# A planner that no longer counts code fetches: the order of one core's queues in a two-layer hybrid kernel

## Chip, cores and metric

The kernel runs on one core of one Trainium2 chip. The metric is the device time of one execution in microseconds (us), the median over runs. Engines are named PE (TensorE), DVE (VectorE), ACT (ScalarE), POOL (GpSimd) and SP (SyncE, which issues most of the DMAs).

## What is computed

```
x = x + deltanet(layernorm(x))     # 16 sequences of 512, width 256, 16 heads of 16
x = x + moe(layernorm(x))          # 16 experts, top 4, and one shared expert
x = x + attention(layernorm(x))    # causal, rms norm of q and k, rope
x = x + moe(layernorm(x))

# deltanet: one state of 16 x 16 per sequence and head, step by step
Sk = einsum('bhde,bhe->bhd', Sm, k_t);  delta = v_t - Sk
Sm = Sm + beta_t * outer(delta, k_t);   o_t = einsum('bhde,bhe->bhd', Sm, q_t)
```

The DeltaNet input is the (16, 512, 256) tensor; its recurrence runs over the sequence.

## The kernel before

The recurrence is cut into 64 chunks (`NT`) of 16 steps for 8 sequences each; two passes of 32 chunks. For each chunk PE projects q, k, v (`p_qk`, `p_v`); POOL takes the powers for norms and gates (`k_pow`); DVE scales and transposes (`k_scale`, `k_turn`); ACT and POOL make masked copies of k (`k_split`, POOL's part is `keo`, L1960, one buffer); PE multiplies keys with keys and queries in two halves (`d_pairs`, L1083); the products go to memory and come back regrouped for two chunks at once (`d_send`, `d_fetch`); DVE inverts the triangular systems row by row (`d_row`, 15 rows, two instructions each); the inverse goes out and back (`d_back`, `d_inverse`). Then comes the serial part, the chain: PE reads the state (`s_read`, L1097), DVE subtracts (`s_rest`, L1450 and L1453), PE applies the inverse (`s_solve`, L1108), ACT copies (`s_took`, L1781), PE adds to the state (`s_add`, L1122), DVE masks it (`s_new`, L1458). `d_out` (PE, L1133) and `s_rows` (DVE, L1469) finish the rows. These PE stages are made of many tiny matmuls on 32 x 32 parts: 64 matmul calls in a read, solve, add or out stage, each two matmul instructions and two weight loads, and half of that in a half of `d_pairs`. Buffers allow seven chunks in flight (`NR`): `p_qk` of chunk m waits for `d_out` of chunk m-7.

The expert layer sorts rows by expert: a group of units (a unit is 512 rows) is routed, its rows are scattered by POOL's indirect DMAs (`x_row`, `x_move`, L2010), then tiles of 128 rows go through PE (`t_turn` L1311, `t_up` L1329, `t_down` L1346) with weights loaded per tile, and POOL gathers the results (`y_gather`, L2019), which DVE sums (`y_sum`, L1719). Groups 0 to 3 belong to the first layer.

The order in which each engine finds its work is written by `stages()`, a planner that runs on the host. It keeps strands (generators); each step of a strand `put`s a stage, which then stands in the queue of every engine that it uses. In the first layer `turn_of` picks the next strand by a clock of planned times: `TAKES` holds what each stage takes on each engine, `free` when an engine is free, `t.at` when a strand's last result is ready. The list is in order of priority: chain, rows, relate, scale, project, solve, fetch, normalise, lift, then routing, the shared expert, sums, tiles and the zero fills; a tile step is forced when more than `EVERY` has passed. A stage that lies in the queues too early or too late is not repaired: engines take their queue in order and wait on semaphores. When the first layer's mixer and shared expert are done, the second layer (`second_setup` onward) interleaves the streams by counting turns and no longer uses the clock.

Before the change the planner also models code arrival. `FINE` names the five stages of tiny matmuls; each sets `arrive` to the begin of the fine stage before it plus `FETCH` = 3.6, and a strand that yields `DENSE` is not able before `arrive`. A set `related` holds `k_split` of chunk m back until both halves of `d_pairs` of chunk m-1 are placed. The sums stream is set to step each `SUMS` = 1.5 us, from PE's planned time.

Of the kernel before, what the change touches and what calls it, by code (L numbers as in the profile page):

```python
# [41 lines left out]
TANH = 12  # L42

LIGHT = 0.35
DENSE = 0.36
FINE = ("s_read", "s_solve", "s_add", "d_out", "d_pairs")
HOP, SLACK, EVERY, SUMS, FETCH = 0.25, 0.6, 2.7, 1.5, 3.6
LOADS = 3.2
TAKES = {
    "ln_stat": [("DVE", 1.1)], "ln_rstd": [("POOL", 1.7)], "ln_norm": [("ACT", 1.2)], "ln_turn": [("PE", 0.5)],  # L50
# [24 lines left out]
class Eng:  # L75


    def __init__(self, e):
        self.e, self.seen = e, {}
# [33 lines left out]
class Strand:  # L113


    def __init__(self, gen):
        self.gen, self.done, self.result, self.credit, self.at, self.dense = gen, False, None, 0.0, 0.0, False

    def step(self):
        if not self.done:  # L120
# [30 lines left out]
def stages():  # L151
# [4 lines left out]
    free, moment, hop = Counter(), [0.0], [HOP]  # L156

    def put(*stage):
        order.append(stage)
        if stage[0][:2] in ("t_", "y_"):  # L160
            moment[0] = free["PE"]
        if stage[0] in FINE:
            begins.append(max(free["PE"], moment[0], arrive[0]))
            arrive[0] = max(arrive[0], begins[-2]) + FETCH
        for engine, us in TAKES.get(stage[0], ()):
            begin = moment[0] if engine == "DMA" else max(free[engine], moment[0])
            moment[0] = free[engine] = begin + us
        moment[0] += hop[0]

    done, paced, arrive, begins = {}, [0.0], [0.0], [0.0, 0.0]  # L170

    def mark(*key):
        done[key] = moment[0]

    def ready(*key):
        return done.get(key, free["PE"] + 1.0) <= free["PE"]

    def turn_of(strands):

        now = free["PE"]  # L180
        live = [t for t in strands if not t.done]
        able = [t for t in live if t.at <= now and (t is not solving or free["DVE"] <= now)]
        able = [t for t in able if not t.dense or now >= arrive[0]]
        t = able[0] if able else min(live, key=lambda t: max(t.at, arrive[0]) if t.dense else t.at)
        if streams[1] in able and now - paced[0] > EVERY:
            t, paced[0] = streams[1], now
        free["PE"] = max(now, t.at, arrive[0] if t.dense else 0.0)
        moment[0], n = t.at, len(order)
        hop[0] = HOP if t is strands[0] else SLACK
        t.dense = t.step() == DENSE  # L190
        if len(order) == n:
            t.at = free["PE"] + 0.2
        elif t is streams[1]:
            t.at = free["PE"]
        elif t is streams[2]:
            t.at = free["PE"] + SUMS
        else:
            t.at = moment[0]

# [6 lines left out]
    def normed(src, ready, n, slots, keep=None):  # L206
# [3 lines left out]
        for j in range(0, n, 2):  # L210
            nth["st"] += 4
            put("ln_stat", src, ready, j, si, sf, nth["st"])
            yield LIGHT
        nth["rs"] += 4
        rs = nth["rs"]
        put("ln_rstd", si, n, nth["st"], rs, keep)
        yield LIGHT
        yield LIGHT
# [26 lines left out]
    pblk, pT = Slots([0, 1]), Slots([0, 1])  # L245
    added, chained = {}, set()

    blocks, split, related = deque(), set(), set()

    def normalise():  # L250
        for n in range(NT // 2):
# [34 lines left out]
    def scale():  # L286
        for m in range(NT):
            while not ready("square", m):
                yield LIGHT
            put("k_pow", m)  # L290
            yield LIGHT
            put("k_scale", m)
            yield LIGHT
            put("k_turn", m)
            yield LIGHT
            while m > 0 and m - 1 not in related:
                yield LIGHT
            put("k_split", m)
            split.add(m)
            mark("split", m)  # L300
            yield LIGHT

    def relate():
        for m in range(NT):
            while not ready("split", m):
                yield LIGHT
            for half in range(2):
                yield DENSE
                mi, mf = yield from misc.take()
                put("d_pairs", m, half, mi, mf)  # L310
                if half:
                    related.add(m)
                yield LIGHT
                put("d_keep", m, half, mi)
                misc.give(mi, "ae", 2 * m + half + 1)
                yield LIGHT
            put("d_send", m)
            mark("sent", m)
            yield LIGHT
# [28 lines left out]
    def chain():  # L348
        for m in range(NT):
            while not ready("inverse", m) or (m >= 24 and m // 4 - 6 not in scattered):  # L350
                yield LIGHT
            if m % 32 == 0:
                put("s_zero", m)
            yield DENSE
            ai, af = yield from misc.take()
            put("s_read", m, ai, af)
            yield LIGHT
            put("s_rest", m, ai)
            yield DENSE
            while m >= 2 and m - 2 not in chained:  # L360
                yield LIGHT
            ui, uf = yield from misc.take()
            put("s_solve", m, ui, uf)
            yield LIGHT
            put("s_took", m, ui)
            misc.give(ui, "ue", m + 1)
            yield DENSE
            outs.append((m, ai))
            mark("took", m)
            if m % 32 < 31:  # L370
                put("s_add", m)
                yield LIGHT
                put("s_new", m)
            yield LIGHT
# [3 lines left out]
    def rows():  # L378
        for m in range(NT):
            while not ready("took", m):  # L380
                yield LIGHT
            while m == 20 and not zeros.done:
                yield LIGHT
            m, ai = outs.popleft()
            yield DENSE
            put("d_out", m, ai)
            chained.add(m)
            yield LIGHT
            put("s_rows", m, ai)
            misc.give(ai, "od", m + 1)  # L390
            placed.add(m)
            mark("rows", m)
            yield LIGHT
# [284 lines left out]
    def heads():  # L678
        for g in range(NG):
            for b in range(UNIT0[g], UNIT0[g + 1]):  # L680
                while b >= NB and b - NB not in attended:
                    yield LIGHT
                while b < NB and b not in risen:
                    yield LIGHT
                yield from head(b)
            while g >= 2 and g - 2 not in summed:
                yield LIGHT
            yield from route(g)
            for J in range(ROWS0[g], ROWS0[g + 1]):
                put("x_row", g, J)  # L690
                yield SCATTER if J < 48 else LIGHT
                while not zeros.done:
                    yield LIGHT
                put("x_move", g, J)
                if J % 4 == 3:
                    scattered.add(J // 4)
                yield SCATTER if J < 48 else LIGHT
                if 64 <= J < 4 * (NU - GROUPS[-1]):
                    for _ in range(SPACE):
                        yield LIGHT  # L700
            filled.add(g)
# [57 lines left out]
    def sums():  # L759
        for g in range(NG):  # L760
            while g not in worked:
                yield LIGHT
            yield LIGHT
            yield LIGHT
            first, last = 4 * ROWS0[g], 4 * ROWS0[g + 1]
            for y in range(first, first + 3):
                put("y_gather", g, y)
                yield LIGHT
            for y in range(first, last):
                J, k = y // 4, y % 4  # L770
                if k == 0:
                    put("y_in", g, J)
                    yield LIGHT
                if y + 3 < last:
                    put("y_gather", g, y + 3)
                if k == 1 and J > ROWS0[g]:
                    put("y_store", J - 1)
                    added_up.add(J - 1)
                yield LIGHT
                put("y_sum", g, J, k)  # L780
            yield LIGHT
            put("y_store", ROWS0[g + 1] - 1)
            added_up.add(ROWS0[g + 1] - 1)
            summed.add(g)
# [12 lines left out]
    streams = [Strand(heads()), Strand(tiles()), Strand(sums())]  # L797
# [6 lines left out]
    fine = [Strand(rows()), Strand(relate())]  # L804
# [3 lines left out]
    while not all(t.done for t in main):  # L808
        turn_of(main + rest)
    while not both.done:  # L810
        turn_of(rest)
# [61 lines left out]
def build(nc, T, out):  # L873
# [152 lines left out]
    def heads(v):  # L1026
        return v.rearrange("p (s e) -> p s e", e=16)

    order = stages()
    flips = sum(1 for stage in order if stage[0] == "t_flip")  # L1030
    s = Sems(nc)
# [1196 lines left out]
```

## Time and profile before

| | us |
|---|---|
| median of 3 runs | 5059.8 |
| lowest and highest | 5052.7, 5060.58 |
| profiled execution | 5052.7 |
| its span, first to last instruction | 5051.5 |
| PE busy in the span | 3728.0 (74%) |
| DVE, POOL, ACT busy | 2500.8, 2069.5, 1986.9 |

The span is one execution; the first layer with its planned order ends at about 2440 us of it, the attention of the second at about 4545 us. "Busy" counts instructions alone; an idle time is put down to the engine whose semaphore came last, or to "issue" when nothing that the profile shows was waited for.

### The profile page before, as it was taken

Reading aid. Unit: us, or ns where it says so; the run is one execution under the profiler, and the core shown is the slowest. Engines: PE = TensorE matmul, PEld = TensorE weight load, DVE = VectorE, ACT = ScalarE, POOL = GpSimd, SP = SyncE. Lnnn points to the kernel's source line nnn. Section 1 sums busy time; section 2 is a strip of 40 time slices with the busy share of each in tenths; the row PEclk is TensorE's granted clock in tenths of the full one; section 3 lists DMA queues with packets and bytes.
Section 4 is the critical chain, followed back from the end, with each engine's and each line's share of the span. In section 5 each row is a group of like instructions: output and inputs, shape, how many; then the busy total and the mean of one; then the engine's idle time right before and its main releaser. Section 6 shows DMA issues by size and latency. Waiting matters only on the chain.

```text
span 5051.5 us, 149262 instructions
## 1 busy us (share of the span) xinstructions
PE 3728.0 (74%) x59853; PEld 2731.3 (54%) x59853; DVE 2500.8 (50%) x7106; ACT 1986.9 (39%) x4956; POOL 2069.5 (41%) x3064
## 2 busy tenths in 40 slices
PE   5767767874478765678568887688878887888685
PEld 3555546763356643467436664466556664566564
DVE  4444434334333244333547665676647763667243
ACT  2212113330123310133446664566646664666343
POOL 5433454115651156510553115731243326333554
PEclk7777767886679966689789998899979998999898
DMA  4333224653336623256434332343334443345565
GB/s 122 82 87 78 59 69 122 163 145 89 90 103 165 172 77 99 62 156 174 136 104 138 104 99 77 103 132 99 105 111 125 138 120 115 91 138 154 183 202 173
DMA packets 697354, 601.36 MB, mean 119 GB/s; under 512 B 337121, under 2 KB 576993, under 8 KB 696033
## 3 DMA queue, kind: packets, MB, share of 16 engines
q1 hardware_dynamic: 647520, 457.54, 32.4%
q0 software_dynamic: 49152, 134.28, 8.2%
q8 instruction: 483, 7.91, 0.7%
q14 instruction: 199, 1.62, 0.1%
HBM read 359.93 MB, written 231.60 MB: 117 GB/s over the span
## 4 chain that ended last, share of the span: by engine, by line
PE 47%; issue 17%; DVE 13%; POOL 10%; ACT 6%; DMA 3%; SPq 2%; another core or an unknown queue 2%; DVEq 0%; ACTq 0%; POOLq 0%
PE psum L1329 8%; PE psum L1346 4%; POOL xbuck L2010 4%; PE psum L1072 3%; PE psum L1176 3%; DVE region L1546 2%; PE psum L1122 2%; PE psum L1108 2%; PE psum L1083 2%; POOL region L1946 2%; PE psum L1311 2%; PE psum L1133 2%; PE psum L1229 2%; PE psum L1097 2%
## 5 line engine op out<-in xcount | busy, mean ns | idle before, releaser
L2019 POOL DMA_INDIRECT yg<-ybuck,words x512 | 507.0, 990 | 544.5 <-DVE acc L1719 320.7
L1329 PE MATMUL psum<-xgT,w 128*128 128x128 f32 x4256 | 634.1, 296 | 125.3 <-DMA w<-in_w13T 54.7
L1329 PEld LDWEIGHTS psum<-xgT,w 128*128 128x128 f32 x4256 | 569.7, 207 | 168.2 <-issue 135.4
L2010 POOL DMA_INDIRECT xbuck<-srow,words x512 | 510.8, 998 | 155.2 <-issue 139.5
L1546 DVE TENSOR_REDUCE region<-psum 128x1 f32<-128x384 f32 (+3 forms) x704 | 419.4, 633 | 157.4 <-PE psum L1201 147.9
L1991 POOL TENSOR_SCALAR_AFFINE_SELECT region<-region 128x128 f32<-128x128 f32 x1024 | 288.2, 302 | 483.7 <-ACT region L1849 471.6
L1849 ACT ACTIVATE region<-psum 128x512 f32<-128x512 f32 (+3 forms) x1024 | 390.5, 455 | 184.5 <-PE psum L1218 171.2
L1346 PE MATMUL psum<-w_w2T,hid 128*128 x1064 | 362.0, 424 | 94.0 <-DVE hid L1709 68.9
L1880 ACT ACTIVATE xgT<-psum 128x256 f32<-128x256 f32 x647 | 247.4, 383 | 377.4 <-PE psum L1311 300.1
L1719 DVE SCALAR_TENSOR_TENSOR acc<-yg,words,acc 128x256 f32<-128x256 f32 x512 | 257.3, 503 | 226.7 <-DMA yg<-ybuck,words 142.3
L1946 POOL TENSOR_TENSOR region<-region 128x32 f32<-128x32 f32 x64 | 349.0, 5453 | 17.7 <-DVE region L1397 12.9
L1356 DVE SCALAR_TENSOR_TENSOR sil<-sil,psum 128x128 f32<-128x128 f32 (+1 forms) x419 | 123.5, 295 | 429.6 <-ACT sil L1895 321.0
L1218 PE MATMUL psum<-region 128*128 128x512 bf16 (+3 forms) x1024 | 270.0, 318 | 56.7 <-ACT region L1842 21.3
L1108 PE MATMUL psum<-region 32*32 32x16 f32 x8192 | 141.0, 194 | 228.9 <-issue 129.1
L1703 DVE TENSOR_TENSOR hid<-sil,psum 128x128 f32<-128x128 f32 x268 | 76.6, 286 | 456.7 <-ACT sil L1893 365.0
L1229 PE MATMUL psum<-region 128*32 128x512 f32 (+3 forms) x2048 | 228.9, 478 | 72.5 <-POOL region L1991 60.5
L1311 PE MATMUL psum<-w_ident,xg 128*128 128x128 f32 x1294 | 264.3, 289 | 12.0 <-DMA xg<-xbuck 7.2
L1198 PE MATMUL psum<-region 96*128 96x128 bf16 (+3 forms) x1024 | 256.8, 315 | 20.6 <-DVE region L1546 7.5
L1108 PEld LDWEIGHTS psum<-region 32*32 32x32 f32 x8192 | 117.6, 124 | 256.7 <-issue 151.9
L1901 ACT ACTIVATE yrow<-psum 128x256 f32<-128x256 f32 x647 | 248.4, 384 | 19.1 <-PE psum L1346 11.3
L1346 PEld LDWEIGHTS psum<-w_w2T,hid 128*128 128x128 f32 x1064 | 176.4, 202 | 133.8 <-issue 126.7
L1083 PE MATMUL psum<-region 32*32 32x64 f32 x8192 | 181.3, 239 | 84.6 <-POOL region L1960 44.4
(229 smaller groups left out, 7722.5 us busy)
## 6 DMA issues: line engine op xcount, KB each, us to landing
w<-in_w13T SPq DMA_DIRECT2D x532, 256.0 KB
xg<-xbuck SPq DMA_DIRECT2D x647, 128.0 KB
ybuck<-yrow SPq DMA_DIRECT2D x647, 128.0 KB
xbuck<-x SPq DMA_DIRECT2D x40, 512.0 KB, 4.1
pairs<-region SPq DMA_DIRECT2D x64, 256.0 KB
region<-pairs SPq DMA_DIRECT2D x512, 16.0 KB
inverse<-region SPq DMA_DIRECT2D x32, 256.0 KB
region<-inverse SPq DMA_DIRECT2D x512, 16.0 KB
```

Source lines behind the costliest of these rows:

```text
L1083: o = e.matmul(psum[p, mi, h % 8 * 64:h % 8 * 64 + 64], keo[p, h % 2, h // 2 * 32:h // 2 * 32 + 32], kqT[m % NR][p, :, h // 2, :], start=T ...
L1108: o = e.matmul(psum[p, mi, h * 16:h * 16 + 16], inv[m % NR][p, h, :], restT[p, h * 16:h * 16 + 16], start=True, stop=True, skip_group_chec ...
L1229: o = e.matmul(psum[32 * a:32 * a + 32, 6, kt * 128:SEQ], vb[:, kt, k % 4 * 4 + a, :], P[w % 16][:, 0:n], start=(kt == 0), stop=(kt == NQ ...
L1311: o = e.transpose(psum[:, mi, k * 128:(k + 1) * 128], xg[I % 5][:, k * 128:(k + 1) * 128], ident[:, :])
L1329: o = e.matmul(psum[:, mi, half], w13[I % 3][:, k, half], xgT[I % 2][:, k, :], start=(k == 0), stop=(k == 1), skip_group_check=True)
L1346: o = e.matmul(psum[:, mi, 0:D], hid[hi][:, 0:128] if f is None else hidT[f % 2], w2T[:, bass.ds(expert.pop(I), 1), :].rearrange("p a b -> ...
L1546: e.tensor_reduce(mx[:, qt, h0:h0 + nh], psum[:, mi, 0:nh * n].rearrange("p (h n) -> p h n", h=nh), AX.X, ALU.max).then_inc(s["mx"], 1)
L1849: e.activation(P[w % 16][:, 0:n], psum[:, mi, 0:n], ACT.Exp, scale=HD ** -0.5).then_inc(s["we"], 1)
L1946: e.tensor_tensor(flat, flat, half32, ALU.pow).then_inc(s["pw"], 1)
L1991: e.affine_select(P[w % 16][:, 0:128], P[w % 16][:, 0:128], pattern=[[1, 128]], compare_op=ALU.is_ge, fill=0.0, base=0, channel_multiplier ...
L2010: e.indirect_dma_start(xbuck[g % 2], bass.IndirectOffsetOnAxis(ap=posu[g % 2][:, J - ROWS0[g], k:k + 1], axis=0), srow[J % 2], None).then_ ...
L2019: e.indirect_dma_start(yg[y % 5], None, ybuck[g % 2][0:TILES_OF[g] * 128, :], bass.IndirectOffsetOnAxis(ap=posu[g % 2][:, j, k:k + 1], axi ...
```

## The change

The planner drops `DENSE`, `arrive`, `begins`, `FETCH`, `SUMS` and `related`. In their place stands `latest`, the last stage placed on PE: directly behind a fine stage the strands in `fine` (rows and relate) are passed over if any other strand is able; the chain is not. The sums stream gets its next time from its own last planned result, and only the `t_` stages, no longer the `y_` stages, begin at PE's planned time. All stages, their instructions, buffers and semaphores stay as they are; their order in the queues may differ.

```diff
--- before.py
+++ after.py
@@ -42,9 +42,8 @@
 TANH = 12
 
 LIGHT = 0.35
-DENSE = 0.36
 FINE = ("s_read", "s_solve", "s_add", "d_out", "d_pairs")
-HOP, SLACK, EVERY, SUMS, FETCH = 0.25, 0.6, 2.7, 1.5, 3.6
+HOP, SLACK, EVERY = 0.25, 0.6, 2.7
 LOADS = 3.2
 TAKES = {
     "ln_stat": [("DVE", 1.1)], "ln_rstd": [("POOL", 1.7)], "ln_norm": [("ACT", 1.2)], "ln_turn": [("PE", 0.5)],
@@ -114,7 +113,7 @@
 
 
     def __init__(self, gen):
-        self.gen, self.done, self.result, self.credit, self.at, self.dense = gen, False, None, 0.0, 0.0, False
+        self.gen, self.done, self.result, self.credit, self.at = gen, False, None, 0.0, 0.0
 
     def step(self):
         if not self.done:
@@ -157,17 +156,16 @@
 
     def put(*stage):
         order.append(stage)
-        if stage[0][:2] in ("t_", "y_"):
+        if stage[0].startswith("t_"):
             moment[0] = free["PE"]
-        if stage[0] in FINE:
-            begins.append(max(free["PE"], moment[0], arrive[0]))
-            arrive[0] = max(arrive[0], begins[-2]) + FETCH
+        if TAKES.get(stage[0], [("", 0)])[0][0] == "PE":
+            latest[0] = stage[0]
         for engine, us in TAKES.get(stage[0], ()):
             begin = moment[0] if engine == "DMA" else max(free[engine], moment[0])
             moment[0] = free[engine] = begin + us
         moment[0] += hop[0]
 
-    done, paced, arrive, begins = {}, [0.0], [0.0], [0.0, 0.0]
+    done, paced, latest = {}, [0.0], [""]
 
     def mark(*key):
         done[key] = moment[0]
@@ -180,20 +178,19 @@
         now = free["PE"]
         live = [t for t in strands if not t.done]
         able = [t for t in live if t.at <= now and (t is not solving or free["DVE"] <= now)]
-        able = [t for t in able if not t.dense or now >= arrive[0]]
-        t = able[0] if able else min(live, key=lambda t: max(t.at, arrive[0]) if t.dense else t.at)
+        if latest[0] in FINE:
+            able = [t for t in able if t not in fine] or able
+        t = able[0] if able else min(live, key=lambda t: t.at)
         if streams[1] in able and now - paced[0] > EVERY:
             t, paced[0] = streams[1], now
-        free["PE"] = max(now, t.at, arrive[0] if t.dense else 0.0)
+        free["PE"] = max(now, t.at)
         moment[0], n = t.at, len(order)
         hop[0] = HOP if t is strands[0] else SLACK
-        t.dense = t.step() == DENSE
+        t.step()
         if len(order) == n:
             t.at = free["PE"] + 0.2
         elif t is streams[1]:
             t.at = free["PE"]
-        elif t is streams[2]:
-            t.at = free["PE"] + SUMS
         else:
             t.at = moment[0]
 
@@ -245,7 +242,7 @@
     pblk, pT = Slots([0, 1]), Slots([0, 1])
     added, chained = {}, set()
 
-    blocks, split, related = deque(), set(), set()
+    blocks, split = deque(), set()
 
     def normalise():
         for n in range(NT // 2):
@@ -293,8 +290,6 @@
             yield LIGHT
             put("k_turn", m)
             yield LIGHT
-            while m > 0 and m - 1 not in related:
-                yield LIGHT
             put("k_split", m)
             split.add(m)
             mark("split", m)
@@ -305,11 +300,8 @@
             while not ready("split", m):
                 yield LIGHT
             for half in range(2):
-                yield DENSE
                 mi, mf = yield from misc.take()
                 put("d_pairs", m, half, mi, mf)
-                if half:
-                    related.add(m)
                 yield LIGHT
                 put("d_keep", m, half, mi)
                 misc.give(mi, "ae", 2 * m + half + 1)
@@ -351,12 +343,11 @@
                 yield LIGHT
             if m % 32 == 0:
                 put("s_zero", m)
-            yield DENSE
             ai, af = yield from misc.take()
             put("s_read", m, ai, af)
             yield LIGHT
             put("s_rest", m, ai)
-            yield DENSE
+            yield LIGHT
             while m >= 2 and m - 2 not in chained:
                 yield LIGHT
             ui, uf = yield from misc.take()
@@ -364,7 +355,7 @@
             yield LIGHT
             put("s_took", m, ui)
             misc.give(ui, "ue", m + 1)
-            yield DENSE
+            yield LIGHT
             outs.append((m, ai))
             mark("took", m)
             if m % 32 < 31:
@@ -382,7 +373,6 @@
             while m == 20 and not zeros.done:
                 yield LIGHT
             m, ai = outs.popleft()
-            yield DENSE
             put("d_out", m, ai)
             chained.add(m)
             yield LIGHT
```

## Rows read from the trace of the kernel before

**Rows 1.** The page: the span, and each engine's busy time.
```profile
span 5051.5 us, 149262 instructions
PE 3728.0 (74%) x59853; PEld 2731.3 (54%) x59853; DVE 2500.8 (50%) x7106; ACT 1986.9 (39%) x4956; POOL 2069.5 (41%) x3064
```

**Rows 2.** Busy time by stretch: each engine, then granted clock, DMA share, GB/s.
```profile
768.00:1118.00 350.00, 287.43 (x5731) 236.07 (x5721) 121.72 (x415) 123.16 (x370) 98.16 (x116) 0.87 0.56 151
1118.00:1500.00 382.00, 206.16 (x6445) 144.06 (x6446) 143.03 (x423) 45.94 (x125) 219.44 (x225) 0.64 0.33 89
1500.00:1790.00 290.00, 229.92 (x4450) 191.16 (x4448) 93.28 (x318) 99.76 (x304) 57.91 (x68) 0.90 0.61 165
...
2170.00:2440.00 270.00, 221.80 (x4226) 192.70 (x4218) 90.55 (x329) 93.42 (x287) 15.60 (x37) 0.92 0.62 173
2440.00:4545.00 2105.00, 1669.80 (x12113) 1153.03 (x12114) 1316.88 (x3429) 1206.37 (x2681) 866.56 (x1711) 0.90 0.37 112
4545.00:5052.00 507.00, 366.04 (x2074) 277.26 (x2072) 225.14 (x662) 218.62 (x682) 240.50 (x305) 0.88 0.58 178
```

**Rows 3.** By stretch, the read stage (L1097) alone: matmuls and weight loads.
```profile
768.00:1118.00 350.00, 8.94 (x768) 8.15 (x768) 0.87 0.56 151
...
1500.00:1790.00 290.00, 6.85 (x640) 6.11 (x640) 0.90 0.61 165
...
2170.00:2440.00 270.00, 6.84 (x640) 6.17 (x640) 0.92 0.62 173
```

**Rows 4.** PE's groups, 0 to 2450 us: busy, mean ns, idle before, releasers.
```profile
L1083 PE MATMUL psum<-region 32*32 32x64 f32 x8192 | 181.3, 239 | 84.6 <-POOL region L1960 44.4 <-issue 40.0
...
L1108 PE MATMUL psum<-region 32*32 32x16 f32 x8192 | 141.0, 194 | 228.9 <-issue 129.1 <-DVE region L1453 70.9 <-DVE region L1450 28.4
L1122 PE MATMUL psum<-region 32*32 32x32 f32 x7936 | 135.7, 224 | 108.1 <-issue 82.2 <-ACT region L1781 25.8
...
L1133 PE MATMUL psum<-region 32*32 32x32 f32 x8192 | 121.6, 217 | 71.6 <-issue 71.5
L1097 PE MATMUL psum<-region 32*32 32x32 f32 x8192 | 115.1, 209 | 64.2 <-issue 45.8 <-DVE region L1458 15.5 <-DVE region L1445 2.8
```

**Rows 5.** Timeline of PE in a sparse stretch: start, duration, group, idle before.
```profile
341.92 1.09 PE L1083 MATMUL psum<-region 32*32 32x64 f32 x64
352.83 1.90 PE L1108 MATMUL psum<-region 32*32 32x16 f32 x128 [9.81 <-DVE region L1453]
...
362.99 1.90 PE L1108 MATMUL psum<-region 32*32 32x16 f32 x127 [1.79 <-issue]
366.62 1.93 PE L1122 MATMUL psum<-region 32*32 32x32 f32 x128 [1.73 <-issue]
370.38 1.93 PE L1133 MATMUL psum<-region 32*32 32x32 f32 x128 [1.83 <-issue]
374.40 1.01 PE L1072 MATMUL psum<-w_attn,xnT 128*128 128x512 f32 x1 [2.09 <-issue]
```

**Rows 6.** DMA queues, 352 to 376 us: packets, MB, share of 16 engines.
```profile
q8 instruction: 6, 0.10, 1.8%
```

**Rows 7.** Timeline of PE in a dense stretch, the second part of a solve stage.
```profile
1024.76 0.37 PE L1108 MATMUL psum<-region 32*32 32x16 f32 x22 [2.29 <-issue]
```

**Rows 8.** Waits of PE in the three dense stretches, in turn: us, times, longest.
```profile
PE psum L1108 <- issue: 9.4, 11, 2.3
...
PE psum L1108 <- issue: 15.8, 12, 8.7
...
PE psum L1108 <- issue: 6.4, 4, 2.6
```

**Rows 9.** Groups of POOL and of DVE, 0 to 2450 us.
```profile
L1960 POOL TENSOR_TENSOR region<-region 128x512 f32<-128x512 f32 x64 | 66.8, 1043 | 406.3 <-PE psum L1083 330.5 <-DVE region L1417 75.4
...
L1719 DVE SCALAR_TENSOR_TENSOR acc<-yg,words,acc 128x256 f32<-128x256 f32 x130 | 67.8, 522 | 88.3 <-DMA yg<-ybuck,words 63.3 <-DMA acc<-x_scratch 18.3 <-issue 4.2
```

**Rows 10.** Timeline of PE, the solve stage of chunk 34.
```profile
1218.65 1.03 PE L1108 MATMUL psum<-region 32*32 32x16 f32 x41 [28.37 <-DVE region L1450]
```

## The prediction

> **What bounds the kernel now.** I read the page first, then busy time by stretch, then the groups of TensorE (PE) instructions of the first layer, then two timelines of PE, the waits of PE, and last the groups of VectorE (DVE) and GpSimd (POOL).
>
> The profiled span is 5051.5 us and the profiled execution took 5052.7 us, 7.1 us under the median of the three runs (5059.8). PE is busy 74% of it, the most of any engine [rows 1]. Nothing of the edit touches the second layer's code: after `second_setup` the order comes from counting steps, not from the planner's clock. So the place to look is the first 2440 us. There two kinds of stretch alternate [rows 2]. In the dense ones (768 to 1118, 1500 to 1790, 2170 to 2440; 910 us) expert tiles fill PE: it is busy 287.4 + 229.9 + 221.8 = 739 us, 81%, at a granted clock of 0.87 to 0.92. In the sparse ones there are no tiles: from 1118 to 1500 PE is busy 206.2 of 382 us at 0.64, and what sets the pace is the loop of the DeltaNet chunks (project, power, pairs, fetch, inverse, read, solve, add, out), since at most seven chunks are in flight (`NR`). A read stage is 128 matmuls; those in the three dense stretches make 768 + 640 + 640 = 2048, so 16 of the 64 chunks run there and 48 in the sparse ones [rows 3].
>
> The wait that the edit is about is the one named "issue". Before the matmuls of the five fine stages (`FINE`) PE sat idle for no releaser 40.0 + 129.1 + 82.2 + 71.5 + 45.8 = 368.6 us [rows 4], 5.8 us per chunk. A burst in a sparse stretch shows its period: fine stages begin at 362.99, 366.62, 370.38, and the work after them at 374.40, so 3.6 to 4.0 us apart, though each is busy only 1.9; between them stand gaps of 1.73, 1.83 and 2.09 us, and in those 24 us the instruction queue brought six packets, one per 4 us [rows 5, 6]. A read, solve, add or out stage has 128 matmuls and as many weight loads, 256 instructions. So code arrives at about one fine stage per 3.6 us, and a stage right behind another one waits. With other work between them it waits less: in a dense stretch a solve stage is still split by 2.29 us of issue [rows 7], but over these stretches the waits are fewer, as (a) counts.
>
> The Trainium skill (Runtime: NRT & Kernel Launch, Instruction fetch mechanics) says that code is refilled in blocks of 256 instructions while the current one executes, and that crossing a block is mostly hidden. The size agrees with the packets above; the hiding does not, by the gaps of 1.7 to 2.1 us. By that rule the first term below would be 0.
>
> **The change part by part.** No instruction is added or removed; only the order in which five engines' queues hold the same stages changes.
>
> (a) The planner forgets the code fetch. Before, a strand that has yielded `DENSE` may run only at `arrive`, 3.6 planned us behind the stage before last, and other work goes in between. Afterwards only the out-rows and pairs strands are held back, and only right behind a fine stage, so one short filler satisfies it; the chain itself is never held. What the planner then places in a burst follows from its table: read 1.2 + 0.25 + 0.95 + 0.25, solve 1.1 + 0.25 + 0.4 + 0.25, add 1.2 + 0.25 + 0.7 + 0.25 = 7.05 us per chunk, and an out stage among them. The chip needs 4 stages x 3.6 = 14.4 us for them. In dense stretches PE is the bound, so each uncovered wait lengthens them. One stage uncovered costs 3.6 less its own 1.2 to 1.3 and about 1.0 of filler that still falls between, so 1.4 us; four make 5.6 us per chunk. What is paid there already: the solve stage alone 9.4 + 15.8 + 6.4 = 31.6 us over 16 chunks, 2.0 [rows 8]; with the other fine stages I take 3. The extra is 2.6 x 16 = **+42 us**. Bounds: 0 (tiles happen to lie between them anyhow, `EVERY` forces one each 2.7 us) and 14.4 - 7.05 = 7.4 for each of 16 chunks, +118.
>
> (b) The same in the 48 sparse chunks. Here the fetch is waited for either way; PE has nothing else to put in between, so the wait is not created, only moved. What changes is what stands behind it. The plan now thinks a chunk takes 7 us where the chip takes 14, so VectorE and ScalarE get the reads' subtractions and copies earlier in their queues, ahead of the rows of the inverse (`d_row`, 480 pairs of instructions) which wait behind them. I take +0.5 us per chunk, **+24 us**; bounds -1.4 and +2 per chunk, -67 and +96 (the lower one is worked out as a rival).
>
> (c) `related` goes: the split of chunk m may now be placed ahead of the pairs of chunk m-1. ScalarE does its half at once, but POOL's `keo` product waits for those pairs whichever way it is queued. It already waits: 330.5 us before L1960 on PE [rows 9]. Queued behind it on POOL are the scatters and gathers, and `k_pow` of the next chunk. The pairs strand is no longer held back by the fetch, so the pairs mostly stand ahead of the split all the same. I take 0, with +-15.
>
> (d) The sums stream (`SUMS`). Before, it steps each 1.5 planned us whatever POOL has in hand; afterwards each step waits in the plan for the gather it placed. DVE stands in order behind a sum: L1719 idled 63.3 us for gathers [rows 9], and once a solve stage stood 28.37 us because of the sums ahead of its subtraction [rows 10]. Placing sums by POOL's plan should take some of that away: **-15 us**, bounds 0 and -63. Group sums finish later, but their users, the routing of two groups on, come hundreds of us after.
>
> The second layer starts from nearly the same state (the three dense stretches are the three groups of tiles whose rows are routed by then, one each); a few tiles left over would be done in the 2105 us of attention or the 507 us behind it [rows 2], where PE is busy 79% and 72%: 0, with +-10.
>
> Sum: 5052.7 + 42 + 24 + 0 - 15 = 5103.7 us for the profiled execution; the median stood 7.1 higher, so **5111 us**, +1.0%.
>
> **The rivals.** *Faster: the old plan overcharges.* A half of the pairs is 64 matmuls, half a block, yet the planner bills it a whole fetch and holds it back; in the burst shown, PE idles 9.81 us right behind one half [rows 5], in which the next half could have run, and the next chunk's split waits for it by `related`. If each turn of the seven-chunk ring gets 10 us shorter, that is 10/7 = 1.4 us per chunk, -67 us over 48 chunks; with (a) at +20 and (d) at -15 the time is 5059.8 - 62 = 4998 us. Against: the same stretch shows fine stages queueing for code right after, so pairs put earlier push the chain later. It decides from the point at which the ring gains more than 1 us per chunk. Chance 0.24.
>
> *No change:* the code wait is hidden as before, because fillers are abundant in dense stretches and absent in sparse ones: within 10 us of 5060 us. The cited rule, by which crossing a block costs next to nothing, would give this too, as nothing would be left to space out. The 368.6 us of issue speak against it. Chance 0.11.
>
> *Much slower:* in-order queues amplify the misfit: every uncovered code wait (up to 118 us in dense stretches) and 1.5 to 2 us in each of 48 sparse chunks (72 to 96 us), nothing back from the sums: 5059.8 + 110 + 80 = 5250 us; its lower part begins at about 5160. For it: the solve stage alone already waits 70.9 + 28.4 = 99.3 us for DVE, 1.6 us per chunk [rows 4]. Chance 0.17.
>
> **How the numbers follow.** Forecast (5070 to 5160): 0.48; much slower 0.17; no change 0.11; faster 0.24. A difference of 0.2%, 10 us, is about what a measurement of this kernel can tell from none. Slower is 0.48 + 0.17 = 0.65, same 0.11, faster 0.24. The range leaves out the outer half of each flank: from 5012 (half-way into the faster case) to 5190. The likeliest case's own range is 5070 to 5160.
>
> **What the changed profile would show.** If (a) holds, "issue" before the five fine groups grows beyond 368.6 us, most of it in dense stretches, whose PE share falls below 81%; fine stages there stand closer together. If (d) holds, DVE's wait for gathers falls below 63.3 us. If (c) is nothing, the wait before L1960 stays near 330 us. If the faster rival holds, the first layer ends before 2440 us though issue waits have grown. I am wrong if the ring's latency outweighs the code waits, or if the tiles done in the first layer shift by tens and the tail past 4545 us grows.

## The result and the profile after

The changed kernel takes 5154.4 us (median of 4 runs, 5138.0 to 5158.8), the kernel before 5060.2: a ratio of 1.0176, interval 1.0150 to 1.0202, 94 us slower. The forecast was 5111 us, slower, within 5012 to 5190. The profiled execution of the changed kernel (5180.7 us, span 5179.1) was 26 us above that median, and the profiled one before was 7.5 us below its own: of the 127.6 us between the two spans some 34 are these two executions'.

The page of the changed kernel, its first lines: the same work in a longer span [rows 1].

```profile
span 5179.1 us, 149179 instructions
PE 3770.6 (73%) x59789; PEld 2767.4 (53%) x59853; DVE 2499.1 (48%) x7106; ACT 1987.3 (38%) x4956; POOL 2069.6 (40%) x3064
```

Busy time by stretch, the changed kernel, columns as in [rows 2]: the three dense stretches, and one sparse stretch behind the first. PE is busy 276.5 + 209.2 + 238.6 = 724.3 of 888 us in the dense ones, 81.6%; before it was 81%.

```profile
828.00:1173.00 345.00, 276.48 (x5860) 227.27 (x5850) 112.04 (x381) 112.42 (x342) 73.38 (x87) 0.87 0.55 148
1173.00:1563.00 390.00, 228.74 (x6881) 161.37 (x6879) 146.47 (x444) 57.32 (x152) 206.29 (x220) 0.65 0.28 73
1563.00:1823.00 260.00, 209.15 (x3522) 175.07 (x3522) 83.83 (x288) 92.36 (x283) 62.83 (x76) 0.93 0.67 190
...
2262.00:2545.00 283.00, 238.63 (x4152) 204.94 (x4151) 97.51 (x353) 92.16 (x283) 41.65 (x67) 0.86 0.63 180
```

To compare exactly I take the first and last up-projection matmul of each group of tiles as the borders. The three dense stretches lasted 303.1 + 277.2 + 259.6 = 839.9 us before and 296.3 + 272.5 + 270.9 = 839.7 after: nothing. The first tile came at 812.8 us before and 873.8 after, +61.0; the sparse stretch between groups 0 and 1 took 365.4 and 371.6, +6.2; between groups 1 and 2, 408.2 and 446.5, +38.3; and from the last tile to the first projection of attention 31.2 and 32.9. So the first layer is 107 us longer, all of it sparse. The second layer, whose stages stand in the same order in both kernels, took 2593.9 and 2614.6 us; the order gives no cause for that. By the medians the change costs 94 us, so some of the 107 us must be scatter between executions too.

The groups of PE in the first layer, 0 to 2600 us, of the changed kernel: pairs, out, add, solve, read.

```profile
L1073 PE MATMUL psum<-region 32*32 32x64 f32 x8192 | 204.8, 252 | 182.3 <-POOL region L1950 134.2 <-issue 47.8
...
L1123 PE MATMUL psum<-region 32*32 32x32 f32 x8192 | 132.6, 223 | 100.6 <-issue 100.6
L1112 PE MATMUL psum<-region 32*32 32x32 f32 x7936 | 130.0, 223 | 94.8 <-issue 80.4 <-ACT region L1771 14.3
L1098 PE MATMUL psum<-region 32*32 32x16 f32 x8192 | 123.7, 191 | 153.2 <-issue 119.3 <-DVE region L1443 26.8 <-DVE region L1440 6.8
L1087 PE MATMUL psum<-region 32*32 32x32 f32 x8192 | 119.7, 210 | 57.6 <-issue 55.2 <-DVE region L1435 2.1
```

Against [rows 4], issue waits rose only from 368.6 to 403.3 us; in the dense stretches, by the same borders, they were 35.3 us before and 40.9 after. What grew is the wait of the pairs for POOL's `keo` product, 44.4 to 134.2 us; what fell is the solve stage's wait for DVE, 99.3 to 33.6 us. POOL and DVE, same stretch:

```profile
L1950 POOL TENSOR_TENSOR region<-region 128x512 f32<-128x512 f32 x64 | 66.6, 1041 | 231.2 <-DVE region L1407 214.2 <-PE psum L1073 16.6
...
L1709 DVE SCALAR_TENSOR_TENSOR acc<-yg,words,acc 128x256 f32<-128x256 f32 x136 | 70.3, 517 | 25.4 <-DMA acc<-x_scratch 24.6
```

The split's product hardly waits for the pairs of the chunk before any more (330.5 to 16.6 us) but for its own transposes (75.4 to 214.2 us), and the pairs wait for it: the front of the ring runs early, and PE stands behind it [rows 9]. The sums no longer wait for gathers at all (63.3 us before).

Running early did not help. I took, for chunks 8 to 23, the mean time from each stage's first instruction to the next one's: from projection to the pairs' last copy 73 us before and 31 after, but then the first row of the inverse came 40.5 us later before and 108.8 after. The ring is held up behind that point: from the first to the last of the 15 rows of the inverse 22.8 us before, 31.0 after. The rows serve two chunks, so 8.2 us more per pair of chunks is 4.1 per chunk, and the pitch from read to read went from 26.9 to 30.8 us. The two sizes fit; that the one makes the other is not shown by them. The loss is made early: the read stage of chunk 24 began at 725 us before and at 826 after, a distance of 101 us; at the last out stage it was 111. Over all 32 inverses of the layer the rows took 32.4 us before and 34.2 after, so long rows alone do not tell the two kernels apart. This timeline of DVE of the changed kernel shows one such inverse (chunks 14 and 15): its first row is at 464.44, its last at 495.12, and the idle times stand behind other instructions.

```profile
464.44 0.15 DVE L1426 TENSOR_TENSOR region<-region 128x2 f32<-128x2 f32 x1
...
469.74 0.42 DVE L1440 TENSOR_TENSOR region<-region,psum 128x256 f32<-128x256 f32 x1 [4.13 <-PE psum L1087]
...
476.04 0.42 DVE L1465 TENSOR_TENSOR x<-psum,xo 128x256 f32<-128x256 f32 x1 [2.37 <-PE psum L1142]
...
477.93 0.69 DVE L1448 TENSOR_TENSOR region<-psum,region 128x512 f32<-128x512 f32 x1 [1.47 <-PE psum L1112]
482.12 0.45 DVE L1459 STREAM_TRANSPOSE x<-psum 128x256 f32<-128x256 f32 x1 [3.50 <-PE psum L1123]
482.49 0.17 DVE L1426 TENSOR_TENSOR region<-region 128x50 f32<-128x50 f32 x1
...
495.12 0.62 DVE L1429 TENSOR_REDUCE region<-region 128x30 f32<-128x450 f32 x1
```

A read, an out projection, an add and an out stage of PE are waited for in turn between the third and the fifth row: 11.5 us of idle, with the rest of the inverse queued behind. The lengthening is about half waits, half work: within the rows of chunks 8 to 23 other instructions were busy 5.5 us per inverse before and 9.8 after.

### The profile page after: what moved, and what is told of

It reads as the page before. It is cut to its first block, busy times and chain, and to the rows that moved or that the text cites. A ratio compares the mean times of both kernels' runs of the same rounds, so it can differ in the third digit from the quotient of the medians.

```text
span 5179.1 us, 149179 instructions
## 1 busy us (share of the span) xinstructions
PE 3770.6 (73%) x59789; PEld 2767.4 (53%) x59853; DVE 2499.1 (48%) x7106; ACT 1987.3 (38%) x4956; POOL 2069.6 (40%) x3064
## 3 DMA queue, kind: packets, MB, share of 16 engines
q1 hardware_dynamic: 647520, 457.54, 31.5%
## 4 chain that ended last, share of the span: by engine, by line
PE 24%; DVE 10%; issue 7%; ACT 5%; POOL 5%; DMA 1%; another core or an unknown queue 1%; SPq 0%; ACTq 0%; DVEq 0%; POOLq 0%
PE psum L1319 4%; PE psum L1166 3%; PE psum L1336 3%; POOL xbuck L2000 2%; DVE region L1536 2%; PE psum L1219 2%; PE psum L1188 2%; PE psum L1311 1%; PE psum L1301 1%; PE psum L1208 1%; PE psum L1240 1%; ACT region L1839 1%; POOL yg L2009 1%; PE psum L1176 1%
## 5 line engine op out<-in xcount | busy, mean ns | idle before, releaser
L1319 PE MATMUL psum<-xgT,w 128*128 128x128 f32 x4256 | 645.6, 300 | 124.9 <-issue 55.4
L1319 PEld LDWEIGHTS psum<-xgT,w 128*128 128x128 f32 x4256 | 581.2, 210 | 168.6 <-issue 129.4
L1073 PE MATMUL psum<-region 32*32 32x64 f32 x8192 | 204.8, 252 | 182.3 <-POOL region L1950 134.2
L1208 PE MATMUL psum<-region 128*128 128x384 bf16 (+3 forms) x960 | 247.2, 313 | 53.9 <-ACT region L1832 20.3
L1073 PEld LDWEIGHTS psum<-region 32*32 32x32 f32 x8192 | 167.5, 128 | 219.0 <-POOL region L1950 140.8
L1891 ACT ACTIVATE yrow<-psum 128x256 f32<-128x256 f32 x647 | 249.0, 385 | 30.6 <-PE psum L1336 16.9
L1301 PEld LDWEIGHTS psum<-w_ident,xg 128*128 128x128 f32 x1294 | 193.6, 151 | 93.2 <-issue 21.5
```

Of the source, the lines that this page charges most:

```text
L1073: o = e.matmul(psum[p, mi, h % 8 * 64:h % 8 * 64 + 64], keo[p, h % 2, h // 2 * 32:h // 2 * 32 + 32], kqT[m % NR][p, :, h // 2, :], start=T ...
L1208: e.matmul(psum[:, mi, 0:n], kT[:, h, keys], qT[:, h, kt * 128:SEQ], start=True, stop=True, skip_group_check=True).then_inc(s["ws"], 1)
L1301: o = e.transpose(psum[:, mi, k * 128:(k + 1) * 128], xg[I % 5][:, k * 128:(k + 1) * 128], ident[:, :])
L1319: o = e.matmul(psum[:, mi, half], w13[I % 3][:, k, half], xgT[I % 2][:, k, :], start=(k == 0), stop=(k == 1), skip_group_check=True)
```

## The experiments

Ratios are to the kernel before, run on the same chip, with 95% intervals. "Rows" is the time from first to last row of the inverse and "pitch" that from read to read, both as means over chunks 8 to 23 of the profiled execution.

**1. The fetch model alone.** The sums are as before. `related` stands in this kernel, but has no effect: once the new rule is in, every stage stands at the same place with and without it. The core of the edit:

```diff
-        able = [t for t in able if not t.dense or now >= arrive[0]]
+        if latest[0] in FINE:
+            able = [t for t in able if t not in fine] or able
```

> The kernel before with the fetch model alone taken out: `latest` in place of `arrive`, no `related`, but the sums still paced by SUMS and PE's planned time. (With the new rule the order is the same with and without `related`, stage by stage.) Theory A, the lost fetch model costs the time in the sparse stretches: ratio to before 1.012 to 1.022, the first DeltaNet output stage ends some 80 to 110 us later, and the wait of PE for POOL's keo product (44.4 us before, 134.2 after) is above 100 us. Rival, the sums cause most of it: ratio below 1.006 and that wait near 44 us.

Measured: 1.0238 (1.0212 to 1.0263), 5168.9 us. Rows 31.0 us, pitch 30.6; the last out stage ended at 2478.0 us, before at 2373.6. Its pairs' group of PE, and POOL's product:

```profile
L1080 PE MATMUL psum<-region 32*32 32x64 f32 x8192 | 200.4, 255 | 164.9 <-POOL region L1957 118.1 <-issue 46.5
...
L1957 POOL TENSOR_TENSOR region<-region 128x512 f32<-128x512 f32 x64 | 66.8, 1044 | 227.7 <-DVE region L1414 227.3
```

So this part costs more than the whole change, a little above the range I had set for the ratio.

**2. The sums alone.**

```diff
-        if stage[0][:2] in ("t_", "y_"):
+        if stage[0].startswith("t_"):
...
-        elif t is streams[2]:
-            t.at = free["PE"] + SUMS
```

> The kernel before with only the sums stream changed (no SUMS, y_ stages not set to PE's planned time). Theory A: ratio 0.995 to 1.005, the wait of DVE for gathers falls from 63.3 us to below 30, as it did in the changed kernel, without use. Rival, the sums cause most of the 1.8%: ratio above 1.010.

Measured: 0.9924 (0.9902 to 0.9947), 5007.4 us: faster, not neutral, so my "without use" was wrong. 1.0238 x 0.9924 = 1.0160, the change's 1.0176 within its interval. The gain stands in the sparse stretch between groups 0 and 1, which took 295.0 us and 365.4 before, and the dense stretch behind it gives 20 us of that back; rows (22.8 us) and pitch (27.0) of the early chunks did not change. The solve stage's group has the waits that fell; before it read 129.1 of issue and 99.3 of DVE [rows 4]. Of its 41 us less of issue only 27 are a gain, as the other fine stages waited longer.

```profile
L1106 PE MATMUL psum<-region 32*32 32x16 f32 x8192 | 125.7, 195 | 139.3 <-issue 87.8 <-DVE region L1451 43.9 <-DVE region L1448 4.6
```

**3. Half a fetch for half a block.**

```diff
-            arrive[0] = max(arrive[0], begins[-2]) + FETCH
+            arrive[0] = max(arrive[0], begins[-2]) + (FETCH / 2 if stage[0] == "d_pairs" else FETCH)
```

> The kernel before with a half of the pairs charged 1.8 us of code arrival in place of 3.6, as it has half a block of instructions. Theory A, the more exact the model of code arrival the better: ratio 0.990 to 1.000, early chunks closer together. Rival B, what helps is that the pairs are held back at all, since they else stand ahead of their keo product in PE's queue: ratio above 1.003, PE's wait for keo above its 44.4 us.

Measured: 1.0005 (0.9989 to 1.0021). Between the two theories. The pitch of chunks 8 to 23 did fall, from 26.9 to 26.0 us, and was given back later: the last out stage came at 2374.7 us, before at 2373.4. The overcharge of my faster rival exists in the early chunks, and is worth nothing in the end. The other theory has its sign, PE's wait for `keo` (65.3 us, before 44.4), but not its time.

**4 and 5. The same two orders with less code.** In both, the add and the out stage are cut to 4 matmul calls of 64; the output lacks what they would add.

```diff
-                for g in range(8):
-                    for b in range(2):
+                for g in range(1):
+                    for b in range(1):
...
-                for h in range(H):
+                for h in range(1):
```

> The kernel before, its order untouched, with the add and the out stages cut to 4 matmul calls of 64 each (the state gets one head of the update, the outputs one head's contribution): a chunk's tiny matmuls shrink from 5 blocks of code to 3. Alone it should be faster than before by 100 to 250 us, since issue waits of 82.2 and 71.5 us stood before these two stages. It is the base for the next kernel. If code never mattered, only the busy time of the two stages goes and part of that is hidden: under 100 us.

> The same cut in the order without the fetch model (the kernel of the first experiment, which was 123 us slower than before). Theory A, late code holds DVE up in the middle of the inverse rows, and only an order that knows of it avoids that: with two fifths of the code gone the lost model matters much less, and this kernel is within 50 us of the cut kernel before. Rival, the order is worse by itself, whatever code costs (pairs too early, rows split): the distance to the cut kernel before stays 90 to 150 us.

Measured: 0.9485 (0.9451 to 0.9520), 4810.7 us, and 0.9656 (0.9628 to 0.9683), 4893.6 us. The add and the out stage of the cut kernel before:

```profile
L1122 PE MATMUL psum<-region 32*32 32x32 f32 x496 | 19.7, 232 | 26.8 <-ACT region L1781 23.3 <-issue 3.5
L1133 PE MATMUL psum<-region 32*32 32x32 f32 x512 | 18.9, 218 | 2.6 <-issue 2.6
```

The cut is worth 252 us, but not as late code alone: these two stages lost 257.3 - 38.6 = 218.7 us of busy time, and the five fine stages 125 us of issue waits. How the 252 us divide between the two is not shown. The distance between the orders is 83 us where it was 123 us: a third less for two fifths less code of the fine stages. It falls between my two brackets: late code, or the time of these stages, has a part in what the order costs, but most of it stays. Rows 19.7 and 28.6 us: still 8.9 apart.

**6. FETCH = 0.**

```diff
-HOP, SLACK, EVERY, SUMS, FETCH = 0.25, 0.6, 2.7, 1.5, 3.6
+HOP, SLACK, EVERY, SUMS, FETCH = 0.25, 0.6, 2.7, 1.5, 0.0
```

> The kernel before with FETCH = 0 in place of 3.6: same strands, same holding back, `related` and sums as before, only the planned code arrival falls to the begin of the fine stage before. Theory A: ratio 1.010 to 1.030, as with the rule of the changed kernel. Rival, the machinery around the number (an extra step per fine stage, `related`) does the work: ratio within 0.995 to 1.005.

Measured: 1.0151 (1.0111 to 1.0191), rows 31.5 us, pitch 30.2. The number does most of it, about two thirds of what experiment 1 lost; the rest goes with the machinery around it.

**7 and 12. Which strands must be held.** One keeps `DENSE` only in the chain, the other only in pairs and out rows. The core of the seventh (the line before `d_out` goes too):

```diff
             for half in range(2):
-                yield DENSE
                 mi, mf = yield from misc.take()
```

> The kernel before with the model kept for the chain (read, solve, add) alone; pairs and out rows are never held back, as nothing of them yields DENSE. Theory A (the chain's true pace is what VectorE's order must know): ratio 0.998 to 1.008. Rival, holding the pairs back is what helps, as they stall PE on their keo product when placed early: ratio above 1.012, and PE's wait for keo above 100 us.

> The counterpart of the seventh experiment: the model kept for pairs and out rows alone, the chain (read, solve, add) never held back; `related`, FETCH and sums as before. If the chain's true pace is what the plan has to know, this loses most of what FETCH = 0 lost (1.0151): ratio 1.009 to 1.020, and the rows of the inverse take 28 us or more in chunks 8 to 23. Rival, any part of the model will do: ratio below 1.006, as with the chain held alone (1.0042).

Measured: the chain alone held 1.0042 (1.0023 to 1.0060), rows 30.9 us, pitch 29.2; the sides alone held 0.9961 (0.9945 to 0.9976), rows 23.4 us, pitch 26.8. The twelfth contradicts what I expected: the chain needs no holding. What the model of code arrival did for the early stretch, it did by holding pairs and out rows back. With the chain alone held the early stretch is almost as slow as without the model (first down-projection of a tile at 859 us; 867 in experiment 1, 818 before), and most of that is regained later, in a way I did not take apart: the last out stage ended at 2377.3 us, before at 2373.6. So for the whole time my rival, that any part of the model will do, stands: either half keeps most of it. And rows as long as in experiment 1 cost far less here, so long rows in the early chunks are not by themselves the loss.

**8, 9 and 10. Rows placed five at a time.**

```diff
                 if i > 2:
                     moment[0] -= hop[0]
-                yield LIGHT
+                if i % 5 == 0:
+                    yield LIGHT
```

In the order of experiment 1:

> The order without the fetch model (first experiment, 123 us slower than before), but a strand step places five rows of the inverse at once, so that in VectorE's queue at most two breaks are left in the fifteen rows. Theory C: the time is lost because other instructions, which wait for late PE work, stand between the rows (first to last row took 31.0 us there, 22.8 before, chunks 8 to 23). Then the rows fall below 24 us and most of the loss is won back: ratio to before below 1.010. Rival: the rows are only where the wait shows, and the chain's late start costs it: ratio 1.015 to 1.028.

Measured: 0.9953 (0.9932 to 0.9974), 5013.8 us, rows 20.7 us, pitch 25.3. From 1.0238 the whole loss is gone, and more. The order of the other stages moved as well: from projection to the pairs' last copy it is 59 us where experiment 1 had 30, and `related` has an effect in this order. So the experiment shows that the loss hangs on rows placed one by one, not that the breaks alone make it. The inverse of chunks 14 and 15 in DVE's timeline of this kernel, its first ten rows in one piece:

```profile
413.32 0.12 DVE L1434 TENSOR_TENSOR region<-region 128x2 f32<-128x2 f32 x1
...
418.30 0.36 DVE L1437 TENSOR_REDUCE region<-region 128x20 f32<-128x200 f32 x1
418.58 0.44 DVE L1467 STREAM_TRANSPOSE x<-psum 128x256 f32<-128x256 f32 x1
```

In the kernel before:

> The same five rows a step in the kernel before. Theory C: its rows are broken too (8.7 us of VectorE idle within 22.8), so it gains as well, but less than the kernel above: ratio 0.980 to 1.000. Rival: the subtraction of the chain now waits behind up to five rows, which costs as much as it brings: ratio 1.000 to 1.010.

Measured: 0.9914 (0.9885 to 0.9943), 4993.0 us, rows 16.7 us, pitch 26.3. This is the kernel with which experiment 8 has to be compared: with rows in blocks the missing model still costs some 21 us, with rows one by one it cost 123. The rows here are 6.1 us shorter than before, yet the pitch fell by only 0.6: the sum of 4.1 us per chunk from 8.2 us of rows does not hold in general. And with the sums of experiment 2:

> The fetch model kept, the sums stream as in the changed kernel (second experiment, ratio 0.9924), and five rows a step. If both gains are real and lie in different places they add: ratio 0.975 to 0.993, faster than any kernel so far. Rival as above: 0.993 to 1.003.

Measured: 0.9908 (0.9876 to 0.9940), 4994.2 us. Within the bracket, but not faster than any kernel so far, as I had expected: experiment 9 alone has 0.9914, and 0.9914 x 0.9924 would be 0.984. The gains do not add, though they seemed to lie in different places; why is open.

**11. Half of the sums edit.** Only `t.at = free["PE"] + SUMS` goes; the `y_` stages still begin at PE's planned time.

> The kernel before with half of the sums edit: the stream takes its next time from its own planned result, but a y_ stage still begins at PE's planned time. Theory D (what helps is that a sum is placed only once the planned gather is done): nearly the whole gain, ratio 0.989 to 0.997. Rival, the planned begin matters, not the pace: 0.998 to 1.003.

Measured: 0.9906 (0.9874 to 0.9938), 4993.2 us: the pace is the whole gain, and the planned begin adds nothing that shows. With experiments 9 and 10 it is the fastest measured, 1.0% under the kernel before and 2.7% under the changed one; the three are not told apart.

## Why the prediction came out as it did

The direction, the range and the likeliest case held: slower, and by 94 us where 51 was named. Two of the terms did not, and the likeliest case held in part by luck: of the 51 us of the sum 42 were a term that came to nothing, and another came out more than four times its size, beyond its own upper bound of +96.

(a) failed. It put +42 us into the dense stretches, on the ground that fine stages would stand closer together there. They lasted 839.9 and 839.7 us. The rule that replaces `arrive` spaces fine stages nearly as well: of the 382 fine stages of the first layer, 146 stood directly behind another in PE's queue before, 154 in experiment 1 and 164 in the changed kernel. Issue waits grew by 35 us in the whole layer and by 5.6 in its dense part, and PE's share there did not fall below 81%. The ground itself was too wide: all 368.6 us of issue were taken for late code, while 163 us of them stand in the crawls that the last section shows.

(b) had the place right and was mis-sized: +24 us stood for what measured +107 in the sparse stretches, with the sums' gain already in it, and 123 us in experiment 1 without it. The step named DVE's queue, with chain instructions ahead of the rows of the inverse. Experiments 8 and 9 bear out the queue: 102 of the 123 us are there only while rows are placed one by one. The reason given was only partly right. I blamed the chain's pace being planned too fast; by experiment 12 the chain may be planned so, as long as pairs and out rows are held back, and by experiments 4 and 5 two thirds of the distance remain with two fifths less code. How much the waits within the rows, the work between them and the early front each cost stays open, as experiment 7 has the long rows and little of the loss. With the sides free, the front work of later chunks (transposes, norms) moves into the time of the rows. In chunks 8 to 23 of experiment 1 DVE's idle within the rows was 13.4 us per inverse, before 8.7, and other work between them grew too: the norm statistics alone were busy 2.1 us, before 0.7.

(c) was 0 and is 0, for a reason I had not seen: with the new rule, and rows placed one by one, `related` never changes the order. The sign in the profile that I named for it was wrong, since the wait of 330.5 us did change partner, to DVE, by the first edit (experiment 1: 227.3 us for DVE, none for PE). Dropping `related` with the fetch model kept was not tried on the chip.

(d) had the right sign and was too small: -15 us for a measured ratio of 0.9924, -38 us. The reason holds in part: up to 2450 us DVE's wait for gathers fell from 63.3 us to nothing in that kernel, as in the changed one; and the solve stage lost 51 us of waiting for DVE and 41 us of issue. But the sign that I named does not belong to the sums alone: in experiment 1, with the sums as before, that wait is 27.8 us.

The second layer's order is the same, as assumed. The faster rival got its first half right (the plan overcharges the pairs, and the pairs are held back by it), but not its gain of 1.4 us per chunk: half the charge brought the pitch to 26.0 us and no time (experiment 3), and releasing pairs and out rows altogether raised it from 26.9 to 29.2 us (experiment 7). The no-change rival was right for the dense stretches and wrong for the sparse ones. The much slower rival had the sparse part nearer (72 to 96 us) and 110 us in dense stretches that measured nothing; what grew was not the solve stage's wait for DVE, which fell from 99.3 to 33.6 us.

The fine stages of this kernel do wait for code: in the burst of [rows 5] each begins 1.3 to 1.4 us after a block of code has landed, and PE idles 1.73 to 2.09 us before it. The Trainium skill (Runtime: NRT & Kernel Launch, Instruction fetch mechanics) says that crossing a block of code is mostly hidden; this trace does not agree, by those gaps. Experiment 4 fits, as the 153.7 us of issue waits [rows 4] of its two cut stages became 6.1, but cannot prove it, since the stages themselves were cut.

## What to carry to other kernels

When a hand-planned order goes wrong, look in each engine's queue for a long run of small dependent instructions (here 30 for an inverse) that the plan lets others break up: each foreign instruction in it can bring its own work and its own wait, and the whole run is late. Try such a run in blocks before refining the model of anything else: here it took most of the model's worth away, 123 us down to 21. An early start of the front of a pipeline brought nothing here, as the time was lost again before the inverse. Where a stream feeds an in-order queue, give it the planned completion of its own last step, not a fixed pace; here that gave 0.8 to 0.9%. Test gains together before adding them up.

## What the runs showed of the hardware

In short stretches PE's tiny matmuls ran at a crawl while POOL issued scatters and gathers. In the kernel before, the solve stage of chunk 34 [rows 10] needed from 1218.65 to about 1239 us for 128 matmuls that take 1.9 us elsewhere: bursts of one to four matmuls began 0.7 or 1.4 us apart. POOL ran twelve indirect DMAs in that time, and no block of PE's code was fetched between 1219 and 1238 us, so late code did not make these gaps. This timeline of PE of the kernel before shows its start:

```profile
1220.90 0.23 PE L1108 MATMUL psum<-region 32*32 32x16 f32 x2 [1.23 <-issue]
1221.61 0.18 PE L1108 MATMUL psum<-region 32*32 32x16 f32 x1 [0.47 <-issue]
```

There are 30 such crawls of five gaps or more in the first layer of the kernel before, 245 us long, and all have indirect DMAs in them; their gaps make 163 of the 368.6 us of issue waits [rows 4], against 167 of 403.3 in the changed kernel. That the indirect DMAs cause them is not shown: no experiment here removed them.

Code came at a limited rate: in the first 2440 us of the kernel before, no two of PE's 362 blocks of code were fetched less than 3.3 us apart, and one transfer took 0.9 to 1.8 us.
